# Softmax tiles transposed by halves of 64 rows into two PSUM banks, and output projections moved to the last slots of attention

**Profile.** How to read it: one execution, slowest core, us unless ns; L and a number is a source line. 1 busy time by engine, 2 the same in 40 slices (tenths; PEclk the granted TensorE clock), 3 DMA queues, 4 the chain that set the end, 5 groups by cost and what they waited for, 6 DMA issues and landing times.

```text
span 327.2 us, 5252 instructions; the slowest of 8 cores (325.6 to 327.2 us)
## 1 busy us (share of the span) xinstructions
PE 315.8 (96%) x1660; PEld 215.4 (66%) x1660; DVE 259.5 (79%) x499; ACT 260.1 (79%) x574; POOL 222.5 (68%) x207
## 2 busy tenths in 40 slices
PE   8999999999899999999999999999899999999995
PEld 8688788887555655555554555555367788888884
DVE  3876888886799999899988888988886676666663
ACT  2878888885699999999999899898972577777762
POOL 2445777894089998999998898879961535555510
PEclk9999999999999999999999999999999999999999
DMA  6486565430000030000300000000000002333000
GB/s 178 132 233 179 139 167 147 132 96 3 0 0 4 0 96 3 0 2 0 95 5 0 0 2 1 3 0 0 2 0 4 0 0 98 96 96 98 1 0 33
DMA packets 21533, 16.74 MB, mean 51 GB/s; under 512 B 3289, under 2 KB 17410, under 8 KB 21506
## 3 DMA queue, kind: packets, MB, share of 16 engines
q1 hardware_dynamic: 21506, 16.41, 17.9%
HBM read 16.14 MB, written 0.26 MB: 50 GB/s over the span
## 4 chain that ended last, share of the span: by engine, by line
PE 80%; DVE 9%; ACT 7%; POOL 2%; issue 2%; DVEq 0%; POOLq 0%
PE psA L1013 13%; PE psA L35 9%; PE psA L36 8%; PE psA L39 8%; PE psO L1039 8%; PE psT L1030 8%; PE psY L35 5%; PE psY L39 5%; PE psY L36 5%; ACT e L821 4%; DVE neg_max L624 3%; PE psT L890 2%; PE psM L35 2%; PE psM L39 2%; PE psM L36 2%
## 5 line engine op out<-in xcount | busy, mean ns | idle before, releaser
L821 ACT ACTIVATE e<-psA,neg_max 128x512 f32<-128x512 f32 x128 | 87.5, 699 | 2.9 <-DVE neg_max L624 2.5
L624 DVE TENSOR_REDUCE neg_max<-psA 128x1 f32<-128x512 f32 x128 | 81.9, 681 | 8.5 <-PE psA L1013 8.2
L556 DVE TENSOR_TENSOR e<-psA,e 128x512 f32<-128x512 f32 (+1 forms) x68 | 44.8, 659 | 35.0 <-ACT e L759 30.1
L463 POOL TENSOR_TENSOR e<-e 128x512 f32<-128x512 f32 x48 | 63.8, 1328 | 5.6
L759 ACT ACTIVATE e<-psA 128x512 f32<-128x512 f32 (+1 forms) x68 | 39.0, 574 | 25.6 <-PE psA L39 23.5
L457 POOL TENSOR_SCALAR e<-e,recips 128x512 f32<-128x512 f32 x48 | 41.9, 873 | 14.9 <-DVE recips L628 14.7
L828 ACT ACTIVATE room<-psT 128x512 f32<-128x512 f32 x60 | 36.9, 614 | 7.1 <-PE psT L1030 6.7
L435 POOL TENSOR_TENSOR wd_lo<-raw_d,wd_hi 128x512 fp32r<-128x512 f32 x15 | 20.3, 1355 | 31.5 <-ACT wd_hi L743 31.5
L1030 PEld LDWEIGHTS psT<-ident,e 128*128 128x128 f32 x240 | 25.2, 140 | 21.9 <-issue 20.1
L1030 PE MATMUL psT<-ident,e 128*128 128x128 f32 x240 | 39.3, 286 | 0.1
L1013 PEld LDWEIGHTS psA<-k_hi,q_hi 64*128 64x128 f32 x128 | 12.0, 183 | 35.3 <-issue 17.7
(11 more groups left out here) (198 smaller groups left out, 734.0 us busy)
## 6 DMA issues: line engine op xcount, KB each, us to landing
raw_g<-in_L_ffn_Wg_dram SPq DMA_DIRECT2D x16, 256.0 KB, 3.0
raw_u<-in_L_ffn_Wu_dram SPq DMA_DIRECT2D x16, 256.0 KB, 3.5
raw_d<-in_L_ffn_Wd_dram SPq DMA_DIRECT2D x16, 256.0 KB, 4.3
room<-in_L_attn_Wq_dram SPq DMA_DIRECT2D x4, 256.0 KB, 6.1
room<-in_L_attn_Wk_dram SPq DMA_DIRECT2D x4, 256.0 KB, 6.2
room<-in_L_attn_Wv_dram SPq DMA_DIRECT2D x2, 256.0 KB, 5.3
room<-in_L_attn_Wo_dram SPq DMA_DIRECT2D x2, 256.0 KB, 5.5
x_a<-in_L_attn_X_dram SPq DMA_DIRECT2D x2, 128.0 KB, 2.6
```

Of the source, the lines that this page charges most:

```text
L463: nc.gpsimd.tensor_tensor(e1[:, i % E1], e1[:, i % E1], e2[:, i % E2], ALU.add).then_inc(probs_pool, 1)
L556: nc.vector.tensor_tensor(hid[:, g % 2, at], psU[g % 2][:, at], gate[:, g % 2, at], ALU.mult).then_inc(hid_done, 1)
L624: nc.vector.tensor_reduce(neg_max[:, i % E1, n:n + 1], psA[i % 2][:, n], axis=AX_X, op=ALU.max, negate=True).then_inc(max_done, 1)
L821: nc.scalar.activation(e, psA[i % 2][:, n], ACT.Exp, bias=neg_max[:, i % E1, n:n + 1], accum_out=sums[:, i % E1, n:n + 1]).then_inc(exp_do ...
```

**Old kernel.**

| | us |
|---|---|
| median of 3 runs | 328.94 (328.89 to 328.96) |
| the profiled execution's own time | 329.04 |
| its span on the slowest core | 327.2 |
| spans of the 8 cores | 325.6 to 327.2 |
| TensorE busy | 315.8 (96%) |
| VectorE busy | 259.5 (79%) |
| ScalarE busy | 260.1 (79%) |
| GpSimd busy | 222.5 (68%) |

**Computes.**

```python
Q = jnp.einsum('bse,hec->bhsc', X, Wq) + bq[None, :, None, :]
K = jnp.einsum('bse,hec->bhsc', X, Wk) + bk[None, :, None, :]
V = jnp.einsum('bse,hed->bhsd', X, Wv) + bv[None, :, None, :]
Q1, Q2 = (Q[..., :d], Q[..., d:])
K1, K2 = (K[..., :d], K[..., d:])
A1 = jnp.einsum('bhqd,bhkd->bhqk', Q1, K1) * s
A2 = jnp.einsum('bhqd,bhkd->bhqk', Q2, K2) * s
P = jax.nn.softmax(A1, axis=-1) - lam * jax.nn.softmax(A2, axis=-1)
O = jnp.einsum('bhqk,bhkd->bhqd', P, V)
Ocat = jnp.transpose(O, (0, 2, 1, 3)).reshape(O.shape[0], O.shape[2], -1)
Y = Ocat @ Wo + bo
Yn = (Y - mu) * jax.lax.rsqrt(var + LN_EPS) * gamma + beta
```

**Change tried.** Three things change together.

- A tile is turned by four pairs of transposes: each takes 64 of the tile's 128 query rows as the 64-row stationary operand and moves 64 columns of the identity. The halves of the rows go to the two banks of a psT that is now two banks wide; the copy out reads from both and restores the order.
- The second bank of psT is the former psY. The value fills use the bank psO, one of them psT's second bank, so that the first weighings move from slot 13 to slot 15. The output projection accumulates in psM, the bank of the query and key fills, which is free only after the last of these: the projections of pairs 0 to 5, formerly at slots 22, 30, ..., 54 and 62, now come at slots 54 to 62.
- The high and low parts of all head pairs' outputs are kept until then in the storage of the query and key weights of heads that have been used.

```diff
-    OB = 2
-    o_hi, o_lo = m.sb("o_hi", [P, OB, S], F32R), m.sb("o_lo", [P, OB, S], F32R)
+    o_hi = [wqk_hi[:, 2 * g:2 * g + 2].rearrange("p h c -> p (h c)") for g in range(PAIRS)]
+    o_lo = [wqk_lo[:, 2 * g:2 * g + 2].rearrange("p h c -> p (h c)") for g in range(PAIRS)]
...
-    psT, psO, psY, psM = m.ps("psT", [P, J, P]), m.ps("psO", [P, S]), m.ps("psY", [P, S]), m.ps("psM", [P, S])
+    psT, psO, psM = m.ps("psT", [P, 2, S]), m.ps("psO", [P, S]), m.ps("psM", [P, S])
...
-    psD = psY
+    psB, psD = psT[:, 0], psT[:, 1]
...
-    M_AT = {2 * n + 1: ("v", n) for n in range(2 * J)}
+    BESIDE = ("v", 1)
+    M_AT = {2 * n - 1: [("v", n)] for n in range(2, 2 * J)}
+    M_AT[1] = [("v", 0), BESIDE]
...
-        return psY[:] if use[0] == "v" else psM[:]
+        return psD if use == BESIDE else psO[:] if use[0] == "v" else psM[:]
...
-    O_HIGH, O_LOW, O_PROJECT = (20, 15), (21, 16), (22, 17)
+    WEIGH_FIRST = [15, 15, 17, 19]
+    O_HIGH, O_LOW = (20, 15), (21, 16)
+    PROJECT_AT = {54: [0], 56: [1, 2], 58: [3], 60: [4], 62: [5]}
...
-        if i >= SPARE_T:
-            n, bank = divmod(i - SPARE_T, 2)
-            return psA[n][:, bank].rearrange("p (k q) -> p k q", q=P)
-        return psT[:]
+        return {SPARE_T: psA[0], SPARE_T + 2: psA[1], SPARE_T + 3: psA[0]}.get(i, psT)
+    def turned(i):
+        return bank_t(i)[:, :, 0:J * D].rearrange("p n (k q) -> p k n q", q=D)
+    def kept(i):
+        h, qt = ORDER[i]
+        return probs_kq[:, h % HB, :, qt * P:(qt + 1) * P].rearrange("p k (n q) -> p k n q", q=D)
...
-            nc.scalar.activation(probs_kq[:, h % HB, :, qt * P:(qt + 1) * P], bank_t(i), ACT.Copy).then_inc(copied_act, 1)
+            nc.scalar.activation(kept(i), turned(i), ACT.Copy).then_inc(copied_act, 1)
...
         def high_o(g):
-            wait(act, wo_done, g - OB + 1)
             act.wait_ge(pv_done, g + 1)
...
         def transpose_p(i):
-            if i >= SPARE_T:
+            if i == 0:
+                pe.wait_ge(*read(BESIDE))
+            if i in (SPARE_T, SPARE_T + 2):
                 pe.wait_ge(exp_done, 2 * (SLOTS - 1 + (i - SPARE_T) // 2))
+            elif i == SPARE_T + 3:
+                wait_copied(SPARE_T + 1)
             else:
-                wait_copied(i)
+                wait_copied(min(i, SPARE_T))
             pe.wait_ge(*mixed(i))
             for kt in range(J):
-                last = nc.tensor.matmul(bank_t(i)[:, kt], e1[:, i % E1, kt * P:(kt + 1) * P], ident[:], start=True, stop=True, is_transpose=True)
+                for n, rows in enumerate((slice(0, D), slice(D, P))):
+                    last = nc.tensor.matmul(bank_t(i)[:, n, kt * D:(kt + 1) * D], e1[rows, i % E1, kt * P:(kt + 1) * P], ident[rows, rows],
+                                            start=True, stop=True, is_transpose=True)
...
         def weigh_last(half):
             if half == 0:
-                pe.wait_ge(*read(M_ORDER[-1]))
+                pe.wait_ge(y_T_done, 1)
...
         def turn_rows(half):
             if half == 0:
-                pe.wait_ge(y_T_done, 1)
-            else:
-                wait_copied(SPARE_T)
+                wait_copied(SPARE_T + 2)
...
         def project_o(g):
             if g == 0:
-                pe.wait_ge(*read(V_USES[-1]))
+                pe.wait_ge(*read(M_HEADS[-1]))
...
-                if (g := pair_due(i, O_PROJECT)) is not None:
+                for g in PROJECT_AT.get(i, []):
                     project_o(g)
```

More of the change, by code:

```diff
@@ L133, in program @@
     psA = [m.ps(f"psA{i}", [P, 2, S]) for i in range(2)]
-    psT, psO, psY, psM = m.ps("psT", [P, J, P]), m.ps("psO", [P, S]), m.ps("psY", [P, S]), m.ps("psM", [P, S])
+    psT, psO, psM = m.ps("psT", [P, 2, S]), m.ps("psO", [P, S]), m.ps("psM", [P, S])
     psG, psU = [psA[0][:, n] for n in range(2)], [psA[1][:, n] for n in range(2)]
-    psD = psY
+    psB, psD = psT[:, 0], psT[:, 1]
     psH = [psM[:, 0:HS], psO[:, 0:HS]]
-    psR = [psY[:, 0:HS].rearrange("p (j e) -> p j e", e=E), psT[:]]
-    psR = [rows[:, 0:HALF] for rows in psR]
+    psR = [rows[:, 0:HS].rearrange("p (j e) -> p j e", e=E) for rows in (psD, psB)]
     tiles = [slice(half * HALF, (half + 1) * HALF) for half in range(HALVES)]
@@ L245, in program @@
     FIRST = [("k", 0), ("q", 0), ("k", 1), ("q", 1)]
-    FIRST_BANK = [psT[:].rearrange("p k q -> p (k q)"), psO[:], psA[1][:, 0], psM[:]]
+    FIRST_BANK = [psB, psO[:], psA[1][:, 0], psM[:]]
     HV = H // 2
-    M_AT = {2 * n + 1: ("v", n) for n in range(2 * J)}
+    BESIDE = ("v", 1)
+    M_AT = {2 * n - 1: [("v", n)] for n in range(2, 2 * J)}
+    M_AT[1] = [("v", 0), BESIDE]
     for h in range(H - 2):
         early = {H - 4: (0, 1), H - 3: (-1, 0)}.get(h, (0, 2))
-        M_AT[h * QT + early[0]] = ("k", h + 2)
-        M_AT[h * QT + early[1]] = ("q", h + 2)
-    M_ORDER = FIRST + [M_AT[i] for i in sorted(M_AT)]
+        M_AT[h * QT + early[0]] = [("k", h + 2)]
+        M_AT[h * QT + early[1]] = [("q", h + 2)]
+    M_ORDER = FIRST + [use for i in sorted(M_AT) for use in M_AT[i]]
     M_HEADS = [use for use in M_ORDER if use[0] != "v"]
@@ L258, in bank_m @@
     def bank_m(use):
-        return psY[:] if use[0] == "v" else psM[:]
+        return psD if use == BESIDE else psO[:] if use[0] == "v" else psM[:]
     def before_m(use):
-        same_bank = V_USES if use[0] == "v" else M_HEADS
+        if use == BESIDE:
+            return None
+        same_bank = [v for v in V_USES if v != BESIDE] if use[0] == "v" else M_HEADS
         n = same_bank.index(use)
@@ L538, in small_biases @@
             dve.wait_ge(rows_turned, 1)
-            nc.vector.tensor_scalar(bq_s[:], psT[:, 0, 0:H], SCORE_SCALE, None, ALU.mult).then_inc(bias_done, 1)
-            nc.vector.tensor_copy(bk_s[:], psT[:, 0, H:2 * H]).then_inc(bias_done, 1)
-            nc.vector.tensor_copy(bo_s[:], psT[:, 0, 2 * H + PAIRS:BIAS_ROWS]).then_inc(bias_done, 1)
+            nc.vector.tensor_scalar(bq_s[:], psB[:, 0:H], SCORE_SCALE, None, ALU.mult).then_inc(bias_done, 1)
+            nc.vector.tensor_copy(bk_s[:], psB[:, H:2 * H]).then_inc(bias_done, 1)
+            nc.vector.tensor_copy(bo_s[:], psB[:, 2 * H + PAIRS:BIAS_ROWS]).then_inc(bias_done, 1)
             dve.wait_ge(bias_done, 6)
-            nc.vector.tensor_scalar(bv_s[:], psT[:, 0, 2 * H:2 * H + PAIRS], one_minus_lam[:], None, ALU.mult).then_inc(bias_done, 1)
+            nc.vector.tensor_scalar(bv_s[:], psB[:, 2 * H:2 * H + PAIRS], one_minus_lam[:], None, ALU.mult).then_inc(bias_done, 1)
         def split_q(n, piece):
@@ L642, in copy_p @@
             dve.wait_ge(probs_T, i + 1)
-            nc.vector.tensor_copy(probs_kq[:, h % HB, :, qt * P:(qt + 1) * P], bank_t(i)).then_inc(copied_dve, 1)
+            nc.vector.tensor_copy(kept(i), turned(i)).then_inc(copied_dve, 1)
         def low_o(g):
             dve.wait_ge(o_hi_done, g + 1)
-            nc.vector.scalar_tensor_tensor(o_lo[:, g % OB], psO[:], bv_s[:, g:g + 1], f32(o_hi[:, g % OB]), ALU.add, ALU.subtract).then_inc(o_lo_done, 1)
+            nc.vector.scalar_tensor_tensor(o_lo[g], psO[:], bv_s[:, g:g + 1], f32(o_hi[g]), ALU.add, ALU.subtract).then_inc(o_lo_done, 1)
         def low_last_o(half):
             dve.wait_ge(o_hi_done, LAST + half + 1)
-            nc.vector.scalar_tensor_tensor(o_lo[:, LAST % OB, cols[half]], psH[half], bv_s[:, LAST:LAST + 1], f32(o_hi[:, LAST % OB, cols[half]]),
+            nc.vector.scalar_tensor_tensor(o_lo[LAST][:, cols[half]], psH[half], bv_s[:, LAST:LAST + 1], f32(o_hi[LAST][:, cols[half]]),
                                            ALU.add, ALU.subtract).then_inc(o_lo_done, 1)
@@ L691, in attention @@
                     low_o(g)
-                if i - M_READ in M_AT:
-                    use = M_AT[i - M_READ]
+                for use in M_AT.get(i - M_READ, []):
                     if use[0] != "v":
@@ L827, in copy_p @@
             act.wait_ge(probs_T, i + 1)
-            nc.scalar.activation(probs_kq[:, h % HB, :, qt * P:(qt + 1) * P], bank_t(i), ACT.Copy).then_inc(copied_act, 1)
+            nc.scalar.activation(kept(i), turned(i), ACT.Copy).then_inc(copied_act, 1)
         def high_o(g):
-            wait(act, wo_done, g - OB + 1)
             act.wait_ge(pv_done, g + 1)
-            nc.scalar.activation(o_hi[:, g % OB], psO[:], ACT.Identity, bias=bv_s[:, g:g + 1]).then_inc(o_hi_done, 1)
+            nc.scalar.activation(o_hi[g], psO[:], ACT.Identity, bias=bv_s[:, g:g + 1]).then_inc(o_hi_done, 1)
         def high_last_o(half):
-            act.wait_ge(wo_done, LAST - OB + 1)
             act.wait_ge(pv_done, LAST + half + 1)
-            nc.scalar.activation(o_hi[:, LAST % OB, cols[half]], psH[half], ACT.Identity, bias=bv_s[:, LAST:LAST + 1]).then_inc(o_hi_done, 1)
+            nc.scalar.activation(o_hi[LAST][:, cols[half]], psH[half], ACT.Identity, bias=bv_s[:, LAST:LAST + 1]).then_inc(o_hi_done, 1)
         def attention():
@@ L860, in attention_end @@
             act.wait_ge(wo_done, LAST - 1)
```

(38 more changed lines are left out.)

**Forecast.** TensorE was taken as the limit before, ScalarE after; 0.06 to 0.11 us over some 45 slots gives 3 to 5 us, the last ten add 2.8 less about 2. Sum: 328.9 less about 4; 325.1 us expected, range 321.6 to 328.7.

**Effect.** New time over old: 0.9868, so faster.

| | us |
|---|---|
| before, median | 328.91 (328.67 to 328.96, 4 runs) |
| after, two of its four runs | 324.23 and 324.78 |
| ratio | 0.9868, 95% interval 0.9844 to 0.9891 |
| spans of the 8 cores after | 321.4 to 322.4 |

The change made the kernel 1.3% faster, about 4.3 us.

What follows compares the result with a forecast made beforehand.

Steps and rivals of the forecast that it cites:

- The pace before: In attention, TensorE sets the pace: busy 39.77 of 40 us between 160 and 200 us, against 37.54 on ScalarE.
- The size of the turning: TensorE's transposes in attention: turning by halves shortens by 0.15 to 0.2 us a slot, all told.
- two halves run side by side: TensorE's transposes: the two passes of a pair should overlap, as the scores' two do; no separate size given.
- keeping the 64-row shape of the scores: TensorE before the transposes: part of the 0.32 us gap should go, though a similar one may open before full-height fills.
- strongest counter-case: TensorE's transposes: eight weight loads lengthen turning 0.05 us in 64 slots, projections save nothing; 332 us; slower overall 0.13.
- The next limit: Steady attention slots: TensorE then needs 2.2 us, ScalarE at 2.31 is the limit; real slot 2.35 to 2.4 us.
- The projections: Output projections leave steady slots, another 0.09 us a slot; four more in the last ten add 2.8, turning repays about 2.
- The pace of 1.99 us: Last ten attention slots before the change: hardly any fills, running at 1.99 us, read from four slots (223.31 to 231.27).
- less about 4: Final sum for the whole kernel: 328.9 us less about 4.

**Why the prediction was right, and where its steps missed.**

**The time.** 325.1 us was forecast and 324.2 and 324.8 were measured, from 328.9. The main cause is the shorter turning (transposing) of the 64 tiles of probabilities on TensorE, which set the pace before. With the four full transposes put back and all else of the change kept, the kernel took 330.0 us, 0.3% more than before it; the turning by halves is thus worth about 5.5 us, of which moving the output projections and value fills takes back 0.9.

**The pace before.** That TensorE set it was read from 39.77 busy us of 40; the chain of waits bears it out, with TensorE on 80% of the span before. It held: with the change that share fell to 58%, and slots 16 to 56 (a slot is the work for one head and 128 queries) became 4.4 us shorter together.

**The size of the turning.** The forecast put it at 0.15 to 0.2 us a slot. The timelines show 0.34 ahead of a weighing, the product with V (0.91 to 0.57 us from the last scores), and 0.17 ahead of a fill, a query or key projection (0.73 to 0.56), 0.25 on average, so this term was too small. Its reasons were of unequal worth. That two halves run side by side matters little: with the halves in turn and not alternating the turning took 0.40 us instead of 0.34. The rest of the way from 0.59 must come from keeping the 64-row shape of the scores and from half the columns in each pass, which no run separated. The Trainium skill, TensorEngine Tiling (Array Packing), section Key Properties, says that a change of tiling mode drains TensorE while a change of tile does not. The traces agree as far as they go: the time from the last score pass to the transposes fell from 0.32 to 0.24 us, and before the change the transposes took 0.59 us ahead of a weighing, another shape, but 0.41 ahead of a full-height fill, the same shape. It can't be all: ahead of a fill the change of shape only moves from before the transposes to behind them, and still 0.17 us went.

**The weight loads.** The forecast's strongest counter-case was that eight loads instead of four would hold the short passes. The loads are no shorter for having half the rows (medians of 138 and 140 ns), yet eight passes took 0.33 us where four had taken 0.59. It did not happen. In the Trainium skill, TensorE: Matmul & The Clock Gate, section LDWEIGHTS (loading the stationary operand), the time of a load goes by its columns and not its rows; 138 against 140 ns for 64 and 128 rows of 128 columns agree.

**The next limit.** This step was wrong. ScalarE was to stop the slots at 2.35 to 2.4 us. Slots 16 to 56 went from 2.45 to 2.34 us (93.60 in 40), close to that, but it was VectorE and GpSimd that stopped them. Between 130 and 200 us VectorE was busy 68.65 of 70 us, GpSimd 67.29 and ScalarE 66.87, and GpSimd's sum and scalings made 37% of the chain of waits. Cutting ScalarE's copies by some 0.2 us a slot changed nothing (324.4 to 324.7 us), and leaving out three quarters of the transposes next to nothing (324.0 to 324.2). Halving the columns of VectorE's scaling and mixing gave 321.2 to 321.8 us, and GpSimd then made 63% of the chain; cutting GpSimd's sum to three quarters of its columns made the cores' spans about 2.2 us shorter, and VectorE then made two thirds of the chain. Neither cut left the other engine alone, so their shares in the limit aren't separated.

The forecast had taken each engine's need from its busy time before, between 160 and 200 us. Two things were wrong with that. The order depends on the stretch: between 120 and 160 us VectorE was busy 38.30 and GpSimd 38.04 of 40 us, and ScalarE 37.19. And the busy time isn't fixed: VectorE's scaling went from 703 to 839 ns when the slots closed up (667 to 703 before and 835 to 844 after on all cores), and with GpSimd's sum cut to 668. Its mixing fell to 786 ns with that cut too; its rise from 914 to 972 with the change is not firm, since between 115 and 205 us it went from 962 to 935 on another core. The likely reason is that VectorE and GpSimd meet more often. The Trainium skill, SBUF — State Buffer, section SBUF: two separate sides, describes a port pair that VectorE and GpSimd take from each other for whole instructions; durations that move with GpSimd's load agree, and no run here shows the port itself.

**The projections.** They were counted as 0.09 us a slot off TensorE in the steady slots and, with four more of them late, as 2.8 us more in the last ten, which the shorter turning repays with about 2. Moved alone, with full transposes, they and the value fills cost 0.9 us: slots 16 to 56 gave back 1.4 us, or 0.035 a slot, and the ten slots from 52 to 62 took 1.7 more. The shorter turning repaid nearly all of that, and in the changed kernel these ten slots are 0.2 us longer than before (23.21 to 23.39) and not the 0.8 of the forecast. The pace of 1.99 us that the forecast gave them holds for four of them only; on average they took 2.32. Moving the projections is the price of the second transpose bank: it frees the bank that their accumulation had held. Shorter turning without moving them was not tried, nor were both halves in one bank.

**Why the sum came out.** In part by luck. The forecast's terms are 3 to 5 us gained in the steady slots and a net loss of 0.8 in the last ones, so 2.2 to 4.2 or about 325.7 us; its "less about 4" leaves the 0.8 out. Measured on one core, the first sixteen slots gained 0.5, for which it had nothing, slots 16 to 56 gained 4.4, and the last six lost 0.7. The turning saved more than forecast and the projections less, and the slots stopped where VectorE and GpSimd held them, which happened to lie near the limit forecast for ScalarE.

**What to carry to other kernels.**

When the busiest engine is relieved, look for the next limit among all engines within ten per cent of it, and over more than one stretch; and don't take their need from busy time alone: VectorE's scaling, which shares its time with GpSimd's work, got longer as the loop tightened (703 to 839 ns). Cutting a fifth of a microsecond a slot from one engine at a time tells whether it holds. Read the chain of waits after each cut as well, as it shows who holds next: here VectorE and GpSimd took turns. On TensorE, count changes of shape between neighbouring passes as well as passes: eight 64-row passes in the shape of the scores ahead of them took 0.33 us ahead of a weighing where four full ones took 0.59.

**What the runs showed of the hardware that was not expected.**

- Eight 64-row transposes of 64 columns take 0.33 to 0.34 us with the halves alternating and 0.40 with the halves in turn: some 0.04 to 0.05 us each, far below the 0.1 us of a full transpose ahead of a fill (0.41 for four), whether neighbours are on different halves or not.
- A copy out of two banks with a four-dimensional pattern costs ScalarE no more than one out of a single bank: 617 against 614 ns on average over 60 copies.
- VectorE's maxima, which read PSUM, kept their duration (680 ns before, 677 after), while its scaling of an SBUF tile took 703 ns before, 839 after, and 668 with GpSimd's sum cut.
- GpSimd's two scalings of an SBUF tile took 803 and 834 ns after the change, and 734 and 766 with VectorE's columns halved; before the change they took 862 and 794, so VectorE's load alone doesn't order them.
